# Expert rows gathered from the node table through a list made by one-hot products, in place of rows scattered to a buffer of expert rows

## The diff under test

The buffer `slot_x` and the scatters into it are gone, with `scatter_to`, `pad_to` and `tile_row`. `route` keeps for each node and choice only its tile and its row in that tile (`slot_tile`, `slot_row`), both taken from `result_at`.

The new phase `list_expert_nodes` inverts this map: for each of the 98 pairs of choice and node tile, VectorE makes two one-hot matrices, of the row in the tile (128 by 128) and of the tile times the node's number (128 by 106), and TensorE adds up their products in one bank of PSUM (128 by 106). The sum is `node_of`: the number of the node for each row (partition) of each tile (column), zero where no node was put. The splitting of the weights stays in this phase; its VectorE half is put between the turns of seven pairs. `experts` then gathers each tile's rows straight from `xn2_tab` by an indirect DMA on GpSimd, and the stores of the results move from GpSimd's queue to SyncE's.

```diff
@@ route
-                do(v.tensor_scalar(start_of, code[n], -float(REGION), float(EXPERTS * REGION), ALU.mult, ALU.add))
-                do(v.tensor_tensor(c.scatter_to[:, n, :], start_of, rank_of[n], ALU.add))
...
-            do(v.tensor_scalar(where, rev, -float(REGION), float(EXPERTS * REGION), ALU.mult, ALU.add))
-            do(v.tensor_tensor(where, where, upto[:, :, NT - 1], ALU.add))
-            do(v.tensor_scalar(c.pad_to[:], where, node[:, 0:1], None, ALU.add))
+            do(v.tensor_scalar(place, c.result_at[:], 7, None, ALU.arith_shift_right))
+            do(v.tensor_copy(c.slot_tile, place))
+            do(v.scalar_tensor_tensor(c.slot_row, c.slot_tile, -float(P), c.result_at[:], ALU.mult, ALU.add))
...
-            do(v.memset(t_row, 0.0))
             for e in range(EXPERTS):
...
-                do(v.tensor_scalar(later, tile_no, first[:, e:e + 1], None, ALU.subtract))
-                do(v.tensor_scalar(later, later, float(P), float(e * REGION), ALU.mult, ALU.add))
-                do(v.tensor_tensor(later, later, inside, ALU.mult))
-                do(v.tensor_tensor(t_row, t_row, later, ALU.add))
             do(v.tensor_copy(c.tile_expert[:], t_expert))
-            do(v.tensor_copy(c.tile_row[:], t_row))
@@ send_to_experts becomes list_expert_nodes (the loads, index copies and scatters are removed)
+    table = c.psum[:, 2, 0:MT]
+    turns = [(n, s) for n in range(2) for s in range(NS)]
+        @block.gpsimd
+        def _(g):
+            g.iota(node, pattern=[[P, NT]], base=0, channel_multiplier=1,
+                   allow_small_or_imprecise_dtypes=True).then_inc(numbered, 1)
         @block.scalar
         def _(a):
             for e in range(EXPERTS):
                 for w, parts in ((w1, c.w1_16), (w2, c.w2_16)):
                     a.activation(parts[:, e, :, 0, :], w[:, e, :, :], ACT.Copy, scale=WS).then_inc(high, 1)
-                if e < NS:
-                    indices(e)
+        @block.vector
+        def _(v):
+            v.wait_ge(numbered, 1)
+            for i, (n, s) in enumerate(turns):
+                if i >= 2:
+                    v.wait_ge(used, i - 1)
+                for j in range(TS):
+                    t = s * TS + j
+                    v.tensor_scalar(row_hot[:, i % 2, j, :], c.iota[:], c.slot_row[:, n, t:t + 1], None, ALU.is_equal)
+                    last = v.tensor_scalar(tile_hot[:, i % 2, j, :], c.iota[:, 0:MT], c.slot_tile[:, n, t:t + 1],
+                                           node[:, t:t + 1], ALU.is_equal, ALU.mult)
+                last.then_inc(hot, 1)
+                if i < EXPERTS:
+                    for k, (w, parts) in enumerate(((w1, c.w1_16), (w2, c.w2_16))):
+                        v.wait_ge(high, 2 * i + k + 1)
+                        v.scalar_tensor_tensor(parts[:, i, :, 1, :], w[:, i, :, :], WS, parts[:, i, :, 0, :],
+                                               ALU.mult, ALU.subtract)
+            v.wait_ge(used, len(turns))
+            v.tensor_copy(c.node_of, table)
+        @block.tensor
+        def _(pe):
+            for i in range(len(turns)):
+                pe.wait_ge(hot, i + 1)
+                for j in range(TS):
+                    last = pe.matmul(table, row_hot[:, i % 2, j, :], tile_hot[:, i % 2, j, :],
+                                     start=(i == 0 and j == 0), stop=(i == len(turns) - 1 and j == TS - 1))
+                last.then_inc(used, 1)
@@ experts
-            def load(i, b):
-                row = sp.value_load(c.tile_row[0:1, ds(i, 1)], min_val=0, max_val=EXPERTS * REGION - P)
-                sp.dma_start(x[:, b, :], c.slot_x[ds(row, P), :]).then_inc(x_ready[b], 16)
...
+            with sp.Fori(0, MT // 2) as q:
+                for b in range(2):
+                    sp.wait_ge(y_out, q * 2 + b + 1)
+                    sp.dma_start(c.slot_y[ds((q * 2 + b) * P, P), :], y[:, b, :]).then_inc(stored[b], 16)
             for b in range(2):
+                sp.wait_ge(stored[b], 16 * (MT // 2))
...
         @block.gpsimd
         def _(gp):
-            with gp.Fori(0, MT // 2) as q:
...
+            for i in range(MT):
+                if i >= 2:
+                    gp.wait_ge(turned, i - 1)
+                gp.indirect_dma_start(out=x[:, i % 2, :], out_offset=None, in_=c.xn2_tab,
+                                      in_offset=bass.IndirectOffsetOnAxis(ap=c.node_of[:, i:i + 1], axis=0)
+                                      ).then_inc(x_ready[i % 2], 16)
```

More of the change, by code:

```diff
@@ L116 @@
 HM = HID // P
-REGION = NP + P
 MT = (2 * NP + EXPERTS * (P - 1)) // P
@@ L251, in __init__ @@
         self.iota_wide = self.scores.rearrange("p a b -> p (a b)")[:, 0:BN * HI // 2].bitcast(F16)
-        self.scatter_to = self.sb("expert_row_of_node", [P, 2, NT], I32)
+        slots = Carver(self.scr, SCR)
+        slots.at = SCR - 4 * NT - MT
+        self.slot_tile, self.slot_row = slots.take([2, NT]), slots.take([2, NT])
+        self.node_of = slots.take([MT], I32)
         self.result_at = self.sb("result_row_of_node", [P, 2, NT], I32)
-        self.pad_to = self.sb("expert_pad_rows", [P, EXPERTS], I32)
         self.tile_expert = self.sb("expert_of_tile", [P, MT], I32)
-        self.tile_row = self.sb("first_row_of_tile", [P, MT], I32)
         self.bd64 = self.sb("diagonal_blocks64", [P, P], F32)
@@ L2211, in route @@
     picked, rank_of = part.take(T8), [part.take([NT]), part.take([NT])]
-    start_of = part.take([NT])
+    start_of, place = part.take([NT]), part.take([2, NT], I32)
     count_i, ntile = part.take([EXPERTS], I32), part.take([EXPERTS])
@@ L2215, in route @@
     where = part.take([EXPERTS])
-    node, tile_no = part.take([1]), part.take([MT])
+    tile_no = part.take([MT])
     inside, later = part.take([MT]), part.take([MT])
-    t_expert, t_row = part.take([MT]), part.take([MT])
+    t_expert = part.take([MT])
     const, vec, pe_done = c.sem("route_const"), c.sem("route_vec"), c.sem("route_counts")
@@ L2338, in send_to_experts @@
     part.at = EXPERTS * HM * D
-    rows = part.take([2, 4, D])
-    zero_rows = part.take([D])
-    to = part.take([2, 2, 4], I32)
+    part.words = SCR - 4 * NT - MT
+    row_hot, tile_hot = part.take([2, TS, P]), part.take([2, TS, MT])
+    node = part.take([NT])
     raw = c.agg.rearrange("p a b -> p (a b)")
@@ L2349, in send_to_experts @@
     w2 = raw[:, words:2 * words].rearrange("p (e k n) -> p e k n", k=HM, n=D)
-    zero, landed = c.sem("pad_rows_zeroed"), [c.sem(f"send_rows_landed{h}") for h in range(2)]
-    idx_ready, begun, sent = c.sem("send_indices_ready"), c.passed, [c.sem(f"rows_sent{h}") for h in range(2)]
+    numbered, hot, used = c.sem("nodes_numbered"), c.sem("slot_hots_made"), c.sem("slot_hots_used")
     high = c.sem("weights_high")
-    PADS = (16 * EXPERTS, 0)
+    table = c.psum[:, 2, 0:MT]
+    turns = [(n, s) for n in range(2) for s in range(NS)]
     with nc.Block() as block:
[L2357 to L2374, removed]
+        @block.gpsimd
+        def _(g):
+            g.iota(node, pattern=[[P, NT]], base=0, channel_multiplier=1,
+                   allow_small_or_imprecise_dtypes=True).then_inc(numbered, 1)
         @block.scalar
         def _(a):
[L2378 to L2381, removed]
             for e in range(EXPERTS):
@@ L2415, in experts @@
     part = Carver(c.scr, SCR)
-    part.at = EXPERTS * HM * D
+    part.at, part.words = EXPERTS * HM * D, SCR - 4 * NT - MT
     x = part.take([2, D])
@@ L2472, in _ @@
         def _(gp):
-            with gp.Fori(0, MT // 2) as q:
-                for b in range(2):
-                    gp.wait_ge(y_out, q * 2 + b + 1)
-                    gp.sem_inc(c.passed, 1)
-                    gp.dma_start(c.slot_y[ds((q * 2 + b) * P, P), :], y[:, b, :]).then_inc(stored[b], 16)
-            for b in range(2):
-                gp.wait_ge(stored[b], 16 * (MT // 2))
+            for i in range(MT):
[4 more added lines that the diff above has]
+                                      ).then_inc(x_ready[i % 2], 16)
         @block.scalar
@@ L3815 @@
 PHASES = (make_constants, prepare_edges, count_degrees, list_edges, scale_by_degrees, gather_first, fold_attention, first_conv,
-          gather_second, first_layer_sum, route, send_to_experts, experts, second_norm, gather_third,
+          gather_second, first_layer_sum, route, list_expert_nodes, experts, second_norm, gather_third,
           fold_second_attention, second_layer_sum, gates, second_mixture)
```

15 lines of the change are left out of this document (4 added, 11 removed).

## The computation

```python
gate_scores = x @ Wg + bg
_, idx = jax.lax.top_k(gate_scores, 2)
mask = jax.nn.one_hot(idx, 8, dtype=x.dtype).sum(axis=-2)
h = jax.nn.gelu(jnp.einsum('td,edh->teh', x, W1) + b1[None], approximate=False)   # 8 experts, 256 -> 512
y = jnp.einsum('teh,ehd->ted', h, W2) + b2[None]                                  # 512 -> 256
out = jnp.einsum('ted,te->td', y, mask)
```

## The kernel as it stood

| | us |
|---|---|
| median of 3 runs | 4273.79 |
| lowest and highest run | 4265.24 and 4279.39 |
| profiled execution, its own time | 4278.33 |
| its span | 4276.7 |
| VectorE's work in `route`, first to last start | 2052.1 to 2091.7 |
| `send_to_experts`, barrier to barrier | 2092.3 to 2250.6 |
| `experts`, barrier to barrier | 2250.6 to 2706.0 |

### Its profile

One profiled execution on the slowest core, in us unless ns is written; L12 is line 12 of the kernel. 1 busy time (PEld: TensorE's weight loads), 2 busy tenths in 40 slices (PEclk: granted clock), 3 DMA queues, 4 the chain that ended last, 5 costly groups with the idle time before them and its releaser, 6 DMA issues. The chain is left out here.

```text
span 4276.7 us, 71608 instructions
## 1 busy us (share of the span) xinstructions
PE 3107.2 (73%) x22118; PEld 2209.0 (52%) x22119; DVE 2700.5 (63%) x8804; ACT 1316.2 (31%) x2899; POOL 1586.9 (37%) x1664
## 2 busy tenths in 40 slices
PE   2542888888598878848107888218999997799798
PEld 1440454555356555638106777115777676567444
DVE  6957777766335977757413444658988774578544
ACT  1201122232133122213013333125555442233554
POOL 1011555554101777732371111465555443233000
PEclk9655799999898999978558999558999998799899
DMA  4103323222202333344441111373333223211000
GB/s 131 74 29 138 92 85 88 86 83 78 69 6 90 104 106 103 106 148 152 151 137 67 64 63 65 123 253 116 102 98 92 81 85 125 74 44 42 23 26 26
DMA packets 238461, 387.43 MB, mean 91 GB/s; under 512 B 33889, under 2 KB 180786, under 8 KB 236563
## 3 DMA queue, kind: packets, MB, share of 16 engines
q0 software_dynamic: 71904, 196.05, 15.4%
q1 hardware_dynamic: 155448, 174.41, 12.3%
q10 hardware_dynamic: 10876, 14.02, 1.0%
HBM read 292.64 MB, written 91.71 MB: 90 GB/s over the span
## 5 line engine op out<-in xcount | busy, mean ns | idle before, releaser
L1020 POOL DMA_INDIRECT xnT<-xn_table,src_i x392 | 374.3, 955 | 405.2 <-PE psum L870 207.8
L1020 POOL DMA_INDIRECT scr<-xn_table,src_i x392 | 373.3, 952 | 340.9 <-PE psum L870 222.9
L1020 POOL DMA_INDIRECT scr<-h_table,src_i x392 | 378.1, 964 | 323.4 <-issue 321.8
L870 PE MATMUL psum<-scr 128*128 128x128 f16 (+1 forms) x4312 | 390.4, 251 | 56.9 <-issue 44.3
L870 PEld LDWEIGHTS psum<-scr 128*128 128x128 f16 (+2 forms) x4312 | 368.3, 140 | 97.0 <-issue 66.7
L609 DVE TENSOR_SCALAR scr<-iota,scr 128x128 f16<-128x128 bf16 x1420 | 376.7, 275 | 35.1 <-PE psum L649 24.9
L610 DVE TENSOR_SCALAR scr<-expert_scores,scr 128x98 f16<-128x98 f16 (+3 forms) x1420 | 398.1, 290 | 0.0
L649 PE MATMUL psum<-scr 128*128 128x98 f16 (+3 forms) x1420 | 253.0, 250 | 125.5 <-DVE scr L610 104.6
L743 ACT ACTIVATE scr<-scr,agg 128x128 f16<-128x128 f16 x710 | 253.3, 396 | 74.0 <-DVE scr L726 67.6
L649 PEld LDWEIGHTS psum<-scr 128*128 128x128 f16 x1420 | 126.7, 99 | 283.2 <-DVE scr L610 201.0
L634 ACT ACTIVATE agg<-psum 128x392 f16<-128x392 f32 x208 | 103.3, 497 | 509.3 <-PE psum L649 509.3
(11 more groups left out here) (469 smaller groups left out, 7042.7 us busy)
## 6 DMA issues: line engine op xcount, KB each, us to landing
scr<-expert_rows SPq DMA_DIRECT2D x106, 128.0 KB, 2.1
expert_results<-scr POOLq DMA_DIRECT2D x106, 128.0 KB, 2.1
scr<-xnT_table SPq DMA_DIRECT2D x98, 128.0 KB
xnT<-xnT_table SPq DMA_DIRECT2D x2, 5376.0 KB, 22.3
agg<-in_L_ffn_W SPq DMA_DIRECT2D x16, 512.0 KB, 9.5
x_table<-scr SPq DMA_DIRECT2D x14, 512.0 KB, 3.3
xn_table<-scr SPq DMA_DIRECT2D x14, 512.0 KB, 4.5
scr<-xn_table SPq DMA_DIRECT2D x14, 512.0 KB, 4.0
```

Source lines behind the costliest of these rows:

```text
L870: last = pe.matmul(bank[b][:, s, :], lhs, hot[:, hot_b, t, :], start=(t == 0 and n == 0), stop=(t == CT - 1 and n == pieces - 1))
L1020: g.indirect_dma_start(out=rows[:, u, t, :], out_offset=None, in_=table, in_offset=bass.IndirectOffsetOnAxis(ap=index(t), axis=0)).then_in ...
```

## On the chip

Run time went down by 2.5%.

The changed kernel takes 4160.4 us (median of 4 runs, 4152.4 to 4174.0), the kernel before 4269.5 on the same chip (4 runs, 4259.2 to 4279.4). The ratio is 0.9751, 95% interval 0.9735 to 0.9767: faster by 109 us. Forecast were 4161, and 113 us less for the profiled execution. The profiled execution of the changed kernel took 4157.3 us, its span is 4155.5.

What follows compares the result with a forecast made beforehand. GpSimd's issuing of scatters bounds the row-sending phase, TensorE the experts' middle. Savings of 10.7 + 92.8 + 1.0 + 0 + 8.6 = 113.1 us take the profiled 4278.3 to 4165.2, median 4161; range 4147 to 4172, 8-in-10 range 4139 to 4198.

Steps and rivals of the forecast that it cites:

- Routing: Routing phase: instructions removed from VectorE's chain outweigh three added ones; 10.7 us less.
- The list: Phase listing the nodes, in place of the scatters: 65.5 us instead of 158.3, 92.8 less.
- rival (a): List phase paced slower: one-hots follow by whole durations, or VectorE waits on TensorE; 10 to 19 us more, chance 0.11.
- TensorE's products hide too: List phase: seven products take 1.5 to 1.9 us, under the 3.1 of VectorE's next turn.
- Rival (b): List phase: one-hots run at two results a cycle; 12 us less, 4149, chance 0.06.
- The experts' start: From the barrier to TensorE's first rows in the experts' phase: GpSimd can issue gathers at once; 1.0 us less.
- A first turning later than 5.3 us: Experts' start: TensorE's first turning later than 5.3 us after its barrier would show the prediction wrong.
- The middle: Middle of the experts' phase: gathers stay hidden, with two tiles' time of 6.6 us for issue and landing; change 0.
- (c): Experts' middle: gathers come late in part; at most 74 us more, half of it taken, 4198, chance 0.08.
- (d): Experts' phase: VectorE starves GpSimd's gathers, making the kernel slower than before; up to 4391, chance 0.03.
- The end: End of the experts' phase: GpSimd's DRAIN runs under the last tiles' work; 8.6 us less.
- Rival (e): DRAINs stay or a like stall appears at a barrier, and the list phase brings little; within 0.3%, chance 0.02.

## Looking back

### Why the prediction was right

**Routing**: 10.6 less, forecast 10.7. The instructions removed were read one by one in the earlier trace rows, and the chain on VectorE was the only thing on the path.

**The list**: 93.4 less, forecast 92.8. The pair was taken at 0.445 us and is 0.44; pair of low parts and seven pairs 5.35 us a turn. The first half of rival (a), one-hots by whole durations, didn't occur: the durations are 0.28 and 0.33, the steps 0.19 and 0.25. Its second half, VectorE waiting on TensorE, occurred for 0.7 us instead of 10 to 19.

The term that was mis-sized here is TensorE's. The step "TensorE's products hide too" took 1.5 to 1.9 us for seven products, from the 1.11 us of the earlier trace rows. That row is of transposes, of which each leaves one MATMUL record; a product of f32 leaves two, with two loads, and takes 0.47 us at the same clock. So the cover was not 3.1 against 1.9: in the six turns without low parts VectorE's 3.08 us stood below TensorE's 3.32, and for two turns VectorE waited, 0.33 each, until the clock rose. It cost 0.7 us; with shorter one-hots and the clock still low TensorE would by these numbers have set the pace, as it did for one turn in the run with the row one-hots at once (a wait of 0.70).

**Rival (b)** was rejected with a wrong reason. "Against it: the form with a scalar from memory isn't" shorter: the 0.06 by which the earlier trace rows differ can't be the missing double rate, since the form with a scalar from memory has that rate; it belongs to the fixed price. The one-hots do run at two results for one of a tensor_tensor. The Trainium skill, VectorE: DVE Perf Modes, section "The perf-mode tier table", has that rate, and the runs agree with it (0.52 against 1.03 ns a result); what fell is the time worked out from it, 0.127 us, since the fixed part is larger. The sum was right because the step itself was taken from a row of nearly the same instruction, and not from a rate.

**The experts' start**: forecast 1.0 less, measured 0.2 more (5.4 us from barrier to first turning, before 5.3). The first gather landed in 4.3 us, not in 2.9, because the 1 MB of second biases is loaded at the same time; the run with the biases later shows it, and also that it can't be had back so. A first turning later than 5.3 us was one of the prediction's own signs of being wrong: the step that failed here is the landing time, which was taken from gathers with no such load beside them, and it cost 1.2 us.

**The middle**: forecast 0, measured 2.1 more (2153.05 to 2593.08 is 440.0 between first turning and last bias, before 437.9). It is not chance: from first to last bias the changed kernel and the five variants of it that keep both the gathers' timing and the stores on SyncE take 425.5 to 425.9 us, the kernel before 423.2, gathers with GpSimd's stores 423.1, loads with SyncE's stores 423.8. So it takes gathers on GpSimd and stores on SyncE together. Between these biases TensorE pauses 16 times without a wait that the profile shows, before and after:

```profile
PE psum L2568 <- issue: 58.6, 16, 4.4
...
PE psum L2538 <- issue: 60.1, 16, 4.6
```

In each pause TensorE's sequencer loads the numbers of the next tiles' experts from `expert_of_tile` into registers. These loads (duration ns min/median/max) in the kernel before, the changed kernel, and the changed kernel with GpSimd's stores:

```profile
L2434 PEldq TENSOR_LOAD <-expert_of_tile x20: 547/603/1951, 2256.2 to 2689.0; - x20
...
L2410 PEldq TENSOR_LOAD <-expert_of_tile x20: 548/601/2189, 2153.4 to 2588.4; - x20
...
L2410 PEldq TENSOR_LOAD <-expert_of_tile x20: 547/693/1961, 2150.1 to 2582.9; - x20
```

Eight of the 20 are long ones, 1.94 to 1.95 us before and 2.12 to 2.19 in the changed kernel. All 20 add up to 23.0 us before, 24.6 in the changed kernel, and 23.3 and 23.0 in the two runs that moved only the stores; the pauses follow them. So 1.5 of the 2.4 us from first to last bias are longer loads of expert numbers; the other 0.9 is TensorE's busy time there, 362.5 us instead of 361.6. Why a load takes longer with gathers on GpSimd and stores on SyncE no run here shows; that stays open. Rivals (c) and (d) didn't occur in the changed kernel: TensorE never waited for rows behind the first ones, and no gather took over 0.97 us. The mechanism of (d) exists, though, as the run with each gather one tile later shows (up to 1.39 us an issue); with two tiles' time it has 2.9 us to hide in.

**The end**: forecast 8.6 less, measured 9.5 (11.8 us from last bias to barrier before, 2.3 after). The two runs that moved only the stores, one to GpSimd and one away, give 8.8 and 9.7. Rival (e) is out: the DRAIN stays, but at a place where it costs nothing.

So 111 us less come of 10.6 + 93.4 - 0.2 - 2.1 + 9.5, and the start and the middle, 3 us worse than forecast, were partly made up by the end and the list. That the median came within 1 us of 4161 is luck: the gain was 109 us and not 113, and the median of the kernel before was 4269.5 beside it and not the 4273.8 from which the forecast was counted.

### What to carry to other kernels

Take the step from one instruction to the next out of a row of the same form, not a duration and not a rate: it holds fixed prices that neither shows. Before an engine's work is called hidden, look whether the row for it is of the same operation (here a transpose stood for a product of f32), and whether the cover holds in the turn with the least beside it. Let a phase end on a hardware queue: what GpSimd has to do behind its last DMA belongs under other work.

### What the hardware showed beyond that

- GpSimd's DRAIN in front of a barrier ended 8.4 to 8.7 us behind the end of GpSimd's last issue, or behind the DRAIN's own beginning where GpSimd had first waited for that DMA to land; so it did in every run for the scatters, the gathers and GpSimd's stores (8.1 in second_norm). It shows 8.4 to 10.3 us, 16.1 in second_norm, since it can begin before the last issues. Without DMAs it lasted 0.03 to 0.55 us in the phases told of here, and 6.7 where GpSimd's own subtractions were still to run (low parts on GpSimd).
- A gather of 128 rows of 1 KB costs GpSimd 0.95 us to issue and lands in 2.9 us. Beside VectorE's work the issue can take longer: in the changed kernel none did, in the run with each gather one tile later 41 of 106 took 1.02 to 1.39 us beside splits of 0.69, and in second_norm one took 12.18 us beside VectorE instructions of 7.7 and 6.0.
- An instruction of GpSimd with two operands in SBUF and VectorE's one-hots exclude each other for whole instructions: 0.28 became 2.2 us.
- Seven f32 products of 128 x 128 by 106 columns take 3.32 us at the 0.50 clock and 1.81 at full clock.
- TensorE's loads of expert numbers into registers took 0.55 to 1.02 us in twelve of 20 cases and 1.94 to 2.19 in the other eight; with what follows them they stand in TensorE's path as pauses of 3.0 to 4.6 us.
